# A transformer block on eight cores: eight PSUM banks dealt to the projections, two sets of score banks, and transposes three units behind the scores

### Which function is being tuned?

```python
def ffn(x, W_r, W_k, W_v, mu_r, mu_k):
    x_prev = shift_by_one_token(x)                 # zeros ahead of token 0
    xr = mu_r * x + (1.0 - mu_r) * x_prev
    xk = mu_k * x + (1.0 - mu_k) * x_prev
    r = sigmoid(xr @ W_r.T)
    k_act = square(relu(xk @ W_k.T))
    return r * (k_act @ W_v.T)

def attn(x, Wq, bq, Wk, bk, Wv, bv, Wo, bo):       # 16 heads of 64
    # row i sees its own chunk of 10 tokens, and what lies before the chunk from i - 25 on
    scores = (q * 64 ** -0.5) @ k.T + chunk_attention_mask(S)
    return softmax(scores) @ v @ Wo.T + bo         # q, k, v = x @ W.T + b

# x is (4, 4096, 1024) float32, all weights (1024, 1024) float32
x = x + 0.5 * ffn(layernorm(x))
x = x + attn(layernorm(x))
x = x + 0.5 * ffn(layernorm(x))
```

### Which lines change?

A new dealer gives all eight PSUM banks in turn to projections and statistics outside attention. Inside attention, projections get banks 0 and 1, scores alternate between banks 2, 3 and banks 4, 5, all transposes share bank 6, and the attention output has bank 7. The probability transposes run three units behind the scores instead of two, in two steps with a projection chunk between, with four exponential buffers instead of three; the exponentials of a unit are one step instead of two, and the value transposes are one step for each unit. Q is computed before V, so V's second half stands beside attention instead of Q's. The normalising of a half stands in one piece at one point of the order, and the mixes follow at set distances. The order at the start and that of the weight splits change too.

```diff
-WORDER = ("fr", "fk", "fv", "K", "V", "Q", "O", "fr", "fk", "fv")
+WORDER = ("fr", "fk", "fv", "K", "Q", "V", "O", "fr", "fk", "fv")
...
+    def place(dense, at):
+
+        out = []
+        for n, d in enumerate(dense):
+            out += [d] + at.get(n, [])
+        return out
+
+    def chain(st, nm, mx, first, gap):
+
+        at = {first: list(st), first + 1: list(nm)}
+        for k, m in enumerate(mx):
+            at.setdefault(first + 2 + gap * k, []).append(m)
+        return at
+
 
     w0, s0 = wsplit(0), sums(0, 0)
-    order = [("xload", 0, 0), ("setup",), ("wstage", 0), ("wstage", 1), ("xload", 0, 1),
+    order = [("xload", 0, 0), ("setup",), ("wstage", 0), ("xload", 0, 1), ("wstage", 1),
              ("wstage", 2), ("wstage", 3)]
-    order += s0[:4] + w0[:1] + s0[4:] + w0[1:2] + stat(0, "f1", 0) + w0[2:]
-    order += norm(0, "f1", 0) + mix(0, "f1", 0)
+    order += s0 + w0[:2] + stat(0, "f1", 0) + w0[2:] + norm(0, "f1", 0)
+    order += weave(mix(0, "f1", 0), sums(0, 1))
     for i in range(NSUP):
         last = i == NSUP - 1
         nblk = len(blocks(i))
         if i == 0:
-            order += weave(proj(0, 0, 0), wsplit(1) + sums(0, 1) + stat(0, "f1", 1) + wsplit(2) + wsplit(3))
-            order += weave(proj(0, 1, 0), norm(0, "f1", 1) + mix(0, "f1", 1), 0, 7)
+            w1, w2, w3 = wsplit(1), wsplit(2), wsplit(3)
+            order += w1[:2]
+            order += place(proj(0, 0, 0) + proj(0, 1, 0),
+                           {0: w1[2:3] + stat(0, "f1", 1), 1: w1[3:], 2: norm(0, "f1", 1), 3: w2[:2], 4: w2[2:],
+                            6: mix(0, "f1", 1)[:1], 8: w3[:2] + mix(0, "f1", 1)[1:2], 9: w3[2:],
+                            10: mix(0, "f1", 1)[2:3], 12: mix(0, "f1", 1)[3:]})
         else:
-            order += weave(proj(i, 0, 0) + proj(i, 1, 0), norm(i, "f1", 1) + mix(i, "f1", 1), 0, 13)
+            order += place(proj(i, 0, 0) + proj(i, 1, 0),
+                           chain([], norm(i, "f1", 1), mix(i, "f1", 1), 0, 2))
         order += proj(i, 0, 1) + proj(i, 1, 1)
         order += proj(i, 2, 0)
-        order += weave(proj(i, 2, 1), stat(i, "at", 0) + norm(i, "at", 0) + split(i, 0))
-        order += weave(proj(i, 3, 0), stat(i, "at", 1) + norm(i, "at", 1) + split(i, 1))
-        order += [("vcarry_in", i)]
-        order += proj(i, 4, 0) + proj(i, 3, 1) + proj(i, 4, 1) + proj(i, 5, 0)
+        order += place(proj(i, 2, 1), chain(stat(i, "at", 0), norm(i, "at", 0), split(i, 0), 1, 0))
+        order += place(proj(i, 3, 0) + proj(i, 4, 0),
+                       chain(stat(i, "at", 1), norm(i, "at", 1), split(i, 1), 1, 1))
+        order += proj(i, 3, 1) + proj(i, 4, 1) + [("vcarry_in", i)] + proj(i, 5, 0)
 
         n = 2 * nblk
-        qb, oa = proj(i, 5, 1), proj(i, 6, 0)
-        for u in range(n + 2):
+        vb, oa = proj(i, 5, 1), proj(i, 6, 0)
+        for u in range(n + 3):
             dense = []
             if u < 4:
-                dense = [qb.pop(0), qb.pop(0)]
-            elif u >= 6:
-                left = n + 2 - u
+                dense = [vb.pop(0), vb.pop(0)]
+            elif u >= 7:
+                left = n + 3 - u
                 take_n = -(-len(oa) // left)
                 dense = [oa.pop(0) for _ in range(take_n)]
             if u < n:
-                if u % 2 == 0:
-                    order.append(("vt", i, u // 2))
-                order += [("sc", i, u // 2, u % 2), ("ex", i, u // 2, u % 2, 0)]
-                if len(dense) > 1:
-                    order.append(dense.pop(0))
-                order.append(("ex", i, u // 2, u % 2, 1))
+                order += [("sc", i, u // 2, u % 2), ("ex", i, u // 2, u % 2)]
+            if u >= 3:
+                order.append(("pt", i, (u - 3) // 2, (u - 3) % 2, 0))
+            order += dense[:1]
+            if u >= 3:
+                order.append(("pt", i, (u - 3) // 2, (u - 3) % 2, 1))
             if 0 <= u - 1 < n:
                 order.append(("rn", i, (u - 1) // 2, (u - 1) % 2))
-            if u >= 2:
-                order.append(("pt", i, (u - 2) // 2, u % 2))
-            order += dense
-            if u >= 2:
-                order.append(("pv", i, (u - 2) // 2, u % 2))
-        assert not qb and not oa
+            order += dense[1:]
+            if u < n:
+                order.append(("vt", i, u // 2, u % 2))
+            if u >= 3:
+                order.append(("pv", i, (u - 3) // 2, (u - 3) % 2))
+        assert not vb and not oa
         order += [("carry", i)]
-        order += weave(proj(i, 6, 1), stat(i, "f2", 0) + norm(i, "f2", 0) + mix(i, "f2", 0))
+        order += place(proj(i, 6, 1), chain(stat(i, "f2", 0), norm(i, "f2", 0), mix(i, "f2", 0), 0, 1))
         if not last:
             order += [("xload", i + 1, 0), ("xload", i + 1, 1)]
-        order += weave(proj(i, 7, 0) + proj(i, 8, 0), stat(i, "f2", 1) + norm(i, "f2", 1) + mix(i, "f2", 1), 0, 13)
+        order += place(proj(i, 7, 0) + proj(i, 8, 0),
+                       chain(stat(i, "f2", 1), norm(i, "f2", 1), mix(i, "f2", 1), 1, 2))
         order += proj(i, 7, 1)
         if last:
             order += proj(i, 8, 1) + proj(i, 9, 0) + [("ystore", i, 0)] + proj(i, 9, 1)
         else:
-            order += weave(proj(i, 8, 1), sums(i + 1, 0) + stat(i + 1, "f1", 0))
-            order += weave(proj(i, 9, 0), sums(i + 1, 1) + stat(i + 1, "f1", 1))
+            order += weave(proj(i, 8, 1), sums(i + 1, 0))
+            order += weave(proj(i, 9, 0), stat(i + 1, "f1", 0) + sums(i + 1, 1), 1)
             order += [("ystore", i, 0)]
-            order += weave(proj(i, 9, 1), norm(i + 1, "f1", 0) + mix(i + 1, "f1", 0), 0, 7)
+            order += place(proj(i, 9, 1),
+                           {0: norm(i + 1, "f1", 0), 1: mix(i + 1, "f1", 0)[:1], 2: mix(i + 1, "f1", 0)[1:2],
+                            3: stat(i + 1, "f1", 1) + mix(i + 1, "f1", 0)[2:3], 4: mix(i + 1, "f1", 0)[3:]})
         order += [("ystore", i, 1)]
...
                 out.append(("wstore", s[1] - 1))
                 if s[1] == 13:
                     out.append(("wstore", 13))
-    return out, bank_of
+    return out
+
+
+def deal_banks(order):
+
+
+
+
+    bank_of, before, held = {}, {}, {}
+    turn, inside, unit = 0, False, 0
+    for s in order:
+        if s[0] == "sc":
+            inside = True
+            mine = (2 + 2 * (unit % 2), 3 + 2 * (unit % 2))
+            unit += 1
+        elif s[0] in ("vt", "pt"):
+            mine = (6,)
+        elif s[0] == "pv":
+            mine = (7,)
+        elif s[0] == "carry":
+            inside = False
+            continue
+        elif s[0] in ("proj", "stat"):
+            size = 2 if inside else 8
+            mine = tuple((turn + k) % size for k in range(2 if s[0] == "stat" else 1))
+            turn += len(mine)
+        else:
+            continue
+        bank_of[s] = mine
+        before[s] = [held.get(b) for b in mine]
+        for k, b in enumerate(mine):
+            held[b] = (s, k)
+    return bank_of, before
 
 
...
-    eb = [M.ap()[:, k * 1024:(k + 1) * 1024] for k in range(3)]
+    eb = [M.ap()[:, k * 1024:(k + 1) * 1024] for k in range(4)]
...
-    gp = [nc.alloc_psum_tensor("gp%d" % k, [128, 512], F32) for k in range(3)]
-    scb = [nc.alloc_psum_tensor("sc%d" % k, [128, 512], F32) for k in range(2)]
-    trb = [nc.alloc_psum_tensor("tr%d" % k, [128, 512], F32) for k in range(2)]
-    pvb = nc.alloc_psum_tensor("pvb", [128, 512], F32)
+    ps_ = [nc.alloc_psum_tensor("ps%d" % k, [128, 512], F32) for k in range(8)]
...
+        elif s[0] == "sc":
+            t.wait_ge(*ex_a.at(*s[1:]))
+        elif s[0] in ("vt", "pt", "pv"):
+            t.wait_ge(*al_v.at(*s))
...
-            _, i, b = step
+            _, i, b, g = step
             q0, nq = blocks(i)[b]
             nk = nq + LC
             t.wait_ge(*in_d.at("all"))
             t.wait_ge(*car_v.at("vin", i))
-            t.wait_ge(*ev_a.at("v", i, 4, 1 if q0 + nq > HALVES[i][0] else 0, NCH - 1))
-            for g in range(2):
-
-                t.wait_ge(*al_v.before())
-                for c in range(4):
-                    ci = 4 * g + c
-                    ins = t.o.transpose(trb[g][0:nk, c * 128:(c + 1) * 128],
-                                        T[:, ci * TS + q0:ci * TS + q0 + nk], idf[:, :])
-                ins.then_inc(*vt_m.tick(i, b, g))
+            t.wait_ge(*ev_a.at("v", i, 5, 1 if q0 + nq > HALVES[i][0] else 0, NCH - 1))
+            bank_free(t, step)
+            for c in range(4):
+                ci = 4 * g + c
+                ins = t.o.transpose(bank(step)[0:nk, c * 128:(c + 1) * 128],
+                                    T[:, ci * TS + q0:ci * TS + q0 + nk], idf[:, :])
+            ins.then_inc(*vt_m.tick(i, b, g))
...
+            bank_free(t, step, 0)
+            bank_free(t, step, 1)
...
-            _, i, b, g = step
+            _, i, b, g, k = step
             q0, nq = blocks(i)[b]
             nk = nq + LC
             u = unit(i, b, g)
```

(114 more changed lines are left out.)

28 lines of the change are left out of this document (11 added, 17 removed).

### Where does the old version spend its time?

The page is one execution under the profiler, slowest core; times in us unless marked ns, Lnnn a source line. Parts: engine busy times, 40 slices in busy tenths (PEclk is TensorE's granted clock), DMA queues, the critical chain, the costliest instruction groups (busy, mean ns, idle before and its releaser), DMA issues.

```text
span 2319.9 us, 46040 instructions; the slowest of 8 cores (2311.1 to 2319.9 us)
## 1 busy us (share of the span) xinstructions
PE 1981.9 (85%) x18060; PEld 1612.4 (70%) x18060; DVE 991.1 (43%) x1835; ACT 668.7 (29%) x1820; POOL 528.4 (23%) x535
## 2 busy tenths in 40 slices
PE   2497988879889998778989999769998999978698
PEld 2475876767778876667777787658785776765666
DVE  5545345553542305653461413654263420464612
ACT  3443333332222213322232223423322221332310
POOL 3204001332321301341330400242321230023300
PEclk9898998989999999889999999889999999979899
DMA  4655392032303132031323122130331213201011
GB/s 133 196 145 177 116 283 81 2 109 110 121 30 142 74 145 75 1 109 54 112 90 146 74 79 105 38 107 12 142 109 73 91 56 120 81 20 50 25 74 41
DMA packets 44676, 217.20 MB, mean 94 GB/s; under 512 B 3274, under 2 KB 19886, under 8 KB 34222
## 3 DMA queue, kind: packets, MB, share of 16 engines
q1 hardware_dynamic: 44462, 214.26, 26.2%
HBM read 176.43 MB, written 37.82 MB: 92 GB/s over the span
## 4 chain that ended last, share of the span: by engine, by line
PE 67%; DVE 13%; issue 8%; ACT 5%; DMA 3%; POOL 3%; DVEq 0%; ACTq 0%; POOLq 0%; SPq 0%
PE gp L473 21%; PE gp L475 20%; PE gp L474 20%; DVE M L676 2%; DVE M L686 2%; DVE PT L818 1%; POOL Al L1053 1%; DVE kt L710 1%; DMA stg<-w_O 1%; PE sc L526 1%; DVE mx L790 1%; DMA stg<-w_K 1%; ACT wsl L860 1%; PE tr L543 1%; DVE PT L820 1%
## 5 line engine op out<-in xcount | busy, mean ns | idle before, releaser
L473 PE MATMUL gp<-Ah,wsl 128*128 128x200 bf16 (+2 forms) x4096 | 1148.8, 280 | 178.7 <-POOL Al L1053 129.4
L474 PE MATMUL gp<-Ah,wsl 128*128 128x200 bf16 (+2 forms) x4096 | 1148.8, 280 | 0.0
L475 PE MATMUL gp<-Al,wsl 128*128 128x200 bf16 (+2 forms) x4096 | 1147.9, 280 | 0.0
L473 PEld LDWEIGHTS gp<-Ah,wsl 128*128 128x128 bf16 x4096 | 410.6, 100 | 274.1 <-issue 191.4
L475 PEld LDWEIGHTS gp<-Al,wsl 128*128 128x128 bf16 x4096 | 409.7, 100 | 83.5 <-issue 1.5
L474 PEld LDWEIGHTS gp<-Ah,wsl 128*128 128x128 bf16 x4096 | 409.3, 100 | 82.8 <-issue 3.2
L473 PE MATMUL gp<-Bh,wsl 128*128 128x200 bf16 (+2 forms) x1024 | 286.1, 279 | 37.5 <-ACT kt L926 32.5
L474 PE MATMUL gp<-Bh,wsl 128*128 128x200 bf16 (+2 forms) x1024 | 286.4, 280 | 0.0
L475 PE MATMUL gp<-Bl,wsl 128*128 128x200 bf16 (+2 forms) x1024 | 286.3, 280 | 0.0
L1071 POOL TENSOR_TENSOR M<-M,ri 100x1000 f32<-100x1000 f32 (+1 forms) x42 | 77.3, 1842 | 605.1 <-DVE ri L804 605.1
L710 DVE TENSOR_TENSOR kt<-kt 128x200 f32<-128x200 f32 (+2 forms) x128 | 67.3, 526 | 340.2 <-ACT kt L926 340.2
(11 more groups left out here) (89 smaller groups left out, 2053.0 us busy)
## 6 DMA issues: line engine op xcount, KB each, us to landing
wsl<-sc_fr SPq DMA_DIRECT2D x14, 2048.0 KB, 8.9
wsl<-sc_fk SPq DMA_DIRECT2D x14, 2048.0 KB, 8.7
wsl<-sc_fv SPq DMA_DIRECT2D x14, 2048.0 KB, 8.2
wsl<-sc_K SPq DMA_DIRECT2D x6, 2048.0 KB, 8.6
wsl<-sc_V SPq DMA_DIRECT2D x6, 2048.0 KB, 8.2
wsl<-sc_Q SPq DMA_DIRECT2D x6, 2048.0 KB, 8.7
wsl<-sc_O SPq DMA_DIRECT2D x6, 2048.0 KB, 8.1
sc_fr<-wsl SPq DMA_DIRECT2D x2, 2048.0 KB, 14.1
```

What stands on the lines that cost most here:

```text
L473: t.o.matmul(out, wpart(slot, 0, ci, d0), hi, start=(ci == 0), stop=False)
L474: t.o.matmul(out, wpart(slot, 1, ci, d0), hi, start=False, stop=False)
L475: ins = t.o.matmul(out, wpart(slot, 0, ci, d0), lo, start=False, stop=(ci == NCH - 1))
```

### How long did it take before?

| what | value |
|---|---|
| time, median of 3 runs | 2319.7 us |
| the profiled execution's own time | 2321.43 us |
| its span, slowest core | 2319.9 us |
| spans of the eight cores | 2311.1 to 2319.9 us |
| PE busy | 1981.9 us (85%) |
| DVE busy | 991.1 us (43%) |
| ACT busy | 668.7 us (29%) |
| POOL busy | 528.4 us (23%) |
| granted TensorE clock, mean of the cores | 0.931 to 0.936 |

### What was expected?

TensorE was taken to bound the kernel, busy 1981.9 of 2319.9 us, with only about 338 us idle within reach. Gains of 25 + 45 + 50 + 20 = 140 us, less 5, gave 2185 us, range 2120 to 2260.

### Did it help?

The kernel now needs 5.2% less time.

| | before | after |
|---|---|---|
| time, median | 2319.61 us (4 runs) | 2199.92 us (4 runs) |
| profiled execution, its own time | 2321.43 us | 2196.05 us |
| its span | 2319.9 us | 2194.5 us |
| PE busy | 1981.9 us | 1965.6 us |
| PE idle (span less busy) | 338.0 us | 228.9 us |

The ratio of after to before is 0.9483, 95% interval 0.9461 to 0.9504: the kernel is faster by 5.2%.

What follows compares the result with a forecast made beforehand.

Steps and rivals of the forecast that it cites:

- Waits for a bank: Projections waited 32.5 us for ACT to empty one of three banks; with eight, about 25 us were expected back.
- The wait for the mixed operand: Of 88.7 us outside the start-up, normalising in one piece and mixing earlier should take some 50 us.
- The split before K: TensorE waited 24.9 us for the split before K; about 20 us of it would go.
- Waits that reappear at the statistics: 5 us taken off the summed gain for waits that would reappear at the statistics.
- Attention: Some 90 us idle over four stages; two score sets and a longer lead would save half, 45 us.
- The strongest case against the forecast: In attention, the single transpose bank costs a wait per fill, three in all 42 units: about 160 us, kernel about 2385.

### Why was the prediction right?

It forecast 2185 us, with a range of 2120 to 2260; 2199.92 was measured. The total held, but one of its four terms had the wrong sign, and gains that it left out made up for it. That the errors offset each other to within 15 us was luck.

The main cause of the measured gain: outside attention the changed kernel takes 1719.8 us where the one before took 1871.4, because TensorE no longer stops at the end of a projection for a bank and stops less at the start of the next for its operand, and the clock then stays fuller. This took both halves of the change. With three banks in place of eight, but the new places of normalising, mixing and splitting, the time outside attention fell by 59.2 us (core 2: 1867.5 to 1808.3). With eight banks and the old places it fell by 12.4 at most, ahead of the first attention stretch (core 0: 1866.6 to 1854.2): the bank waits went, and the wait for the mixed operand grew by as much (24.2 to 33.5 us in the second stage). Both together gave 146.9 us on core 2, about twice the sum of the two.

Point by point:

- Waits for a bank, 25 of 32.5 us to be gained: all 32.5 went. But this sum did not price the banks. With three banks and the new places the time outside attention was 87.7 us longer than with eight on core 2, since a piece of normalising holds up the emptying of banks by up to 6.3 us. The step treated the two parts as terms that add; half of the gain comes only when both are there.
- The wait for the mixed operand, 50 of 88.7 us outside the start-up: 39.0 were gained. The right mechanism, a little too large. The start-up's part, which the forecast left alone, grew from 40.7 to 45.6.
- The split before K, 20 of 24.9 us: all 24.9 went.
- Waits that reappear at the statistics, 5 us to be lost: these waits fell instead, from 32.4 to 19.0 us.
- Attention, 45 us to be gained: 26.2 us were lost. This is the step that failed. It weighed a longer lead and two sets of score banks against a single bank for all transposes, and took the single bank for the smaller matter. With a second bank for half of the probability transposes, and no other edit, attention fell from 474.7 to 419.6 us and the kernel from 0.948 to 0.927 of before's time. The strongest case against the forecast named this cause, three waits of 1.3 us for each unit, 160 us; the trace after has 54 waits for the emptying of transposes, 12 of them of the product, with 77.1 us. By the order, a projection or another step stands between two fills in most units. Counting fills against what stands between them, unit by unit, would have shown that units 4 to 6 have nothing there.
- What was left out: the clock. The prediction put only idle time within reach, and this premise failed. Outside attention the same matmuls were busy 38.0 us less (1620.6 to 1582.6 us), as the granted clock of the third stage's fr and fk rose from 0.93 to 1.00. In attention it worked against the change: the third stage's clock fell from 0.91 to 0.83, its idle time stayed (22.5 and 21.0 us), and its loss is all slower matmuls. Over the four stretches 21.7 of the 26.2 us lost are busy time (361.3 to 383.0).
- Also left out: in the changed kernel the old attention would itself have been faster. With the old order and banks in attention and all else as changed, attention took 399.2 us, and 409.9 with Q instead of V beside it, where the kernel before took 448.5. The code gives a likely cause: each transpose now waits for its own bank instead of for all of VectorE's earlier work; no run isolated it. The new attention thus cost 75.5 us against what the old order would have given in the same kernel.

The Trainium skill, page "Perfetto Trace Analysis", section "Matmul Optimizations", advises to use all eight PSUM banks and to run matmuls back to back in batches. These runs agree with the second, and with the first only under a condition: eight banks with the old places gained 12.4 us at most, ahead of the first attention stretch, and the attention of this change uses all eight banks and is slower than with a different split of the same eight.

### What carries over to other kernels?

More banks let TensorE run ahead of the engines that empty them, and that pays in full only if the next operand is ready sooner too: move the work that makes it forward in the same change, and price the two together. When banks are dealt by role, count for each role the fills in one turn of the loop and what stands between them; a bank that is filled three times in a turn by work that depends on its emptying can need a partner more than a role that is filled once, as here. An idle microsecond of TensorE costs more than itself where it brings down the clock of the matmuls beside it.

### What did the runs show of the hardware?

All eight cores ran mostly dense bf16 matmuls at the full clock level for long. The kernel after, from 485 to 865 us and from 994 to 1370 us, on its slowest core (each window ends some 40 us into attention):

```profile
485.00:865.00 380.00, 373.67 (x3520) 315.89 (x3519) 159.76 (x302) 111.59 (x304) 87.66 (x90) 1.00 0.30 106
994.00:1370.00 376.00, 371.48 (x3498) 314.11 (x3496) 158.87 (x300) 110.85 (x301) 85.62 (x89) 1.00 0.30 106
```

PE is busy for over 98% of both, and the granted clock is 1.00. In the same windows it is 0.99 or 1.00 on the other seven cores. It does not always hold: with three banks, core 0 was granted 0.81 from 120 to 230 us, with PE busy for 108.47 of 110 us. That the clock held through 380 us of eight cores' work, and that it was 0.53 over 33 us of short matmuls with 8.3 us of gaps, is what made a change of waits into a change of busy time.
